# GpSimd negates the means and adds epsilon for the layer norms; the QK projection starts on the rounded rows

### Which function is being tuned?

```python
h = layernorm(concat(class_token, patches @ W + b) + pos) * gamma + beta     # norm 0 in the kernel
n1 = layernorm(h)                                                            # norm 1
q, k, v = rope(n1 @ wq), rope(n1 @ wk), n1 @ wv                              # 12 heads of 16
h = h + softmax(causal(q @ k.T / 4)) @ v @ w_proj
n2 = layernorm(h)                                                            # norm 2
out = h + common_expert(n2) + dropped * unique_expert(n2)                    # routed feed-forward, 4 + 4 experts
# layernorm(x) = (x - mean) / sqrt(var + 1e-5)
```

### Which lines change?

`stats` on VectorE ends with the aggregated mean and variance; the two small operations that follow it (negated mean, variance plus epsilon) are made by GpSimd at the head of `root`, for all three norms. `qk` is split: `qk_heads` makes the eight matmuls that read the rounded rows, waiting for `n1hi_done` alone, and `qk_rests` makes the four that read the rest, after the bank has been read. Both token tiles' heads come before any rest.

```diff
-                def qk(at, t):
-                    if t == 0:
-                        first_image(at, w_ready, 5)
-                        first_image(at, pad_set, 6)
-                        bank_over(pe, at, "N1T")
-                    wait(pe, emb_sum[t], at, 1, 2, IMAGES)
-                    for c in range(2):
-                        mm = split3(pe, q_bank[t][0:T, 0:2 * C], n1t[0][:, c, t * T:(t + 1) * T],
-                                    n1t[1][:, c, t * T:(t + 1) * T], whi[:, c, QK], wlo[:, c, QK], c == 0, c == 1)
-                    mm.then_inc(qk_done[t], 1)
+                def qk_heads(at):
+                    first_image(at, w_ready, 5)
+                    first_image(at, pad_set, 6)
+                    wait(pe, n1hi_done, at, 1, 1)
+                    for t in range(2):
+                        wait(pe, emb_sum[t], at, 1, 2, IMAGES)
+                        for c in range(2):
+                            x_, out_ = n1t[0][:, c, t * T:(t + 1) * T], q_bank[t][0:T, 0:2 * C]
+                            pe.matmul(out_, x_, whi[:, c, QK], start=(c == 0), stop=False, skip_group_check=True)
+                            pe.matmul(out_, x_, wlo[:, c, QK], start=False, stop=False, skip_group_check=True)
+                def qk_rests(at):
+                    bank_over(pe, at, "N1T")
+                    for t in range(2):
+                        for c in range(2):
+                            mm = pe.matmul(q_bank[t][0:T, 0:2 * C], n1t[1][:, c, t * T:(t + 1) * T], whi[:, c, QK],
+                                           start=False, stop=(c == 1), skip_group_check=True)
+                        mm.then_inc(qk_done[t], 1)
...
-                    qk(i(2), 0)
-                    qk(i(2), 1)
+                    qk_heads(i(2))
+                    qk_rests(i(2))
...
                     ins.then_inc(mv_done[n], 1)
-                    wait(dve, mv_done[n], at, 1, 1)
-                    dve.tensor_scalar(neg_mean[n][:], mv[n][:, :, 0], -1.0, None, ALU.mult)
-                    dve.tensor_scalar(var_eps[n][:], mv[n][:, :, 1], EPS, None, ALU.add).then_inc(ve_done[n], 1)
...
                     wait(pool, used_before, at, 1, 0)
+                    wait(pool, mv_done[n], at, 1, 1)
+                    pool.tensor_scalar(neg_mean[n][:], mv[n][:, :, 0], -1.0, None, ALU.mult)
+                    pool.tensor_scalar(var_eps[n][:], mv[n][:, :, 1], EPS, None, ALU.add).then_inc(ve_done[n], 1)
                     wait(pool, ve_done[n], at, 1, 1)
                     pool.tensor_tensor(rstd[n][:], var_eps[n][:], half[:], ALU.pow).then_inc(root_done[n], 1)
```

More of the change, by code:

```diff
@@ L577, in n1_turn @@
                     turn(n1, n1t_done)
-                def qk(at, t):
+                def qk_heads(at):
                     if at is None:
                         return
-                    if t == 0:
-                        first_image(at, w_ready, 5)
-                        first_image(at, pad_set, 6)
-                        bank_over(pe, at, "N1T")
-                    wait(pe, emb_sum[t], at, 1, 2, IMAGES)
-                    for c in range(2):
-                        mm = split3(pe, q_bank[t][0:T, 0:2 * C], n1t[0][:, c, t * T:(t + 1) * T],
-                                    n1t[1][:, c, t * T:(t + 1) * T], whi[:, c, QK], wlo[:, c, QK], c == 0, c == 1)
-                    mm.then_inc(qk_done[t], 1)
+                    first_image(at, w_ready, 5)
[8 more added lines that the diff above has]
+                def qk_rests(at):
+                    if at is None:
+                        return
+                    bank_over(pe, at, "N1T")
[4 more added lines that the diff above has]
+                        mm.then_inc(qk_done[t], 1)
                 def v(at):
```

### Where does the old version spend its time?

The page is one execution under the profiler, slowest core; times in us unless marked ns, Lnnn a source line. Parts: engine busy times, 40 slices in busy tenths (PEclk is TensorE's granted clock), DMA queues, the critical chain, the costliest instruction groups (busy, mean ns, idle before and its releaser), DMA issues. The chain is left out here.

```text
span 2069.5 us, 52707 instructions
## 1 busy us (share of the span) xinstructions
PE 1754.6 (85%) x17731; PEld 1576.4 (76%) x17731; DVE 1494.3 (72%) x3795; ACT 1120.3 (54%) x2261; POOL 1221.7 (59%) x1653
## 2 busy tenths in 40 slices
PE   2689999999999999999999998357889998986874
PEld 2578787778778887888788876247889998976774
DVE  3478888888888888889888974466696664544443
ACT  2256666666666666666666664123456664644433
POOL 3356667777777777777777763401126666543444
PEclk9789999999999999999999995568899999998887
DMA  2345556666666666666666643461223768315350
GB/s 77 111 119 149 143 168 193 183 184 189 195 182 182 190 192 184 183 193 195 185 179 190 195 131 106 148 236 43 61 69 120 252 240 312 127 50 153 62 142 5
DMA packets 156451, 321.62 MB, mean 155 GB/s; under 512 B 40617, under 2 KB 98194, under 8 KB 156204
## 3 DMA queue, kind: packets, MB, share of 16 engines
q1 hardware_dynamic: 130508, 277.68, 44.2%
q0 software_dynamic: 25696, 40.79, 7.5%
HBM read 358.51 MB, written 124.48 MB: 233 GB/s over the span
## 5 line engine op out<-in xcount | busy, mean ns | idle before, releaser
L1062 DVE TENSOR_REDUCE s_row_max<-psum 100x4 f32<-100x800 f32 (+2 forms) x320 | 282.1, 899 | 17.9 <-PE psum L635 16.4
L883 ACT ACTIVATE s_p_k<-psum 100x800 f32<-100x800 f32 (+2 forms) x320 | 240.2, 774 | 79.2 <-PE psum L663 79.2
L1277 POOL TENSOR_TENSOR s_rstd<-s_var_eps,s_minus_half 100x2 f32<-100x2 f32 x192 | 137.2, 715 | 235.2 <-DVE s_var_eps L1007 232.2
L1621 POOL DMA_INDIRECT out_rows<-s_c_y,s_c_idx_out x106 | 107.0, 1009 | 259.6 <-DVE s_c_y L1817 226.5
L177 PE MATMUL psum<-s_wemb_hi,s_x_hi 128*100 128x192 f32 x768 | 205.5, 268 | 36.5 <-DVE s_x_lo L957 34.1
L1312 POOL TENSOR_SCALAR_AFFINE_SELECT s_p_k<-s_p_k 100x400 f32<-100x400 f32 (+2 forms) x320 | 194.1, 617 | 71.1 <-DVE s_xs L994 37.1
L177 PE MATMUL psum<-s_w_hi,s_n1t_hi 128*100 128x384 f32 (+1 forms) x512 | 161.7, 316 | 54.6 <-DVE s_n1t_lo L1026 54.3
L1800 DVE TENSOR_TENSOR s_c_act_lo<-s_c_act,s_c_act_hi 128x512 fp32r<-128x512 f32 x159 | 109.1, 692 | 127.9 <-ACT s_c_act_hi L1775 124.5
L179 PE MATMUL psum<-s_wemb_hi,s_x_lo 128*100 128x192 f32 x768 | 199.8, 260 | 0.0
L178 PE MATMUL psum<-s_wemb_lo,s_x_hi 128*100 128x192 f32 x768 | 199.3, 259 | 0.0
L1706 PE MATMUL psum<-s_c_w,s_c_act_hi 128*128 128x384 f32 x636 | 188.0, 364 | 8.5 <-DVE s_c_y L1817 8.4
(11 more groups left out here) (254 smaller groups left out, 6087.2 us busy)
## 6 DMA issues: line engine op xcount, KB each, us to landing
s_c_w<-w_parts SPq DMA_DIRECT2D x53, 1536.0 KB
s_c_w<-w_parts SPq DMA_DIRECT2D x53, 1152.0 KB
s_x_in<-in_x SPq DMA_DIRECT2D x64, 600.0 KB, 5.7
s_u_w<-w_parts SPq DMA_DIRECT2D x19, 1536.0 KB
s_q_stack<-qk_dram SPq DMA_DIRECT2D x384, 75.0 KB, 2.6
s_k_stack<-qk_dram SPq DMA_DIRECT2D x384, 75.0 KB, 2.6
s_c_rows<-sorted_rows SPq DMA_DIRECT2D x53, 452.0 KB, 3.5
expert_in<-s_packed SPq DMA_DIRECT2D x64, 353.1 KB
```

Source lines behind the costliest of these rows:

```text
L883: ins = act.activation(dst.rearrange("p (s a) q -> p a s q", a=2), t_banks[:, :, at0:at0 + (b - a) * n].rearrange("p a (s q) -> p a s q", ...
L1062: ins = dve.tensor_reduce(rmax[at.u % 2][:, t, 0:HEADS].rearrange("p (a s) -> p a s", a=2)[:, :, a:b], s_banks[:, :, at0:at0 + (b - a) * n ...
L1277: pool.tensor_tensor(rstd[n][:], var_eps[n][:], half[:], ALU.pow).then_inc(root_done[n], 1)
```

### How long did it take before?

| | us |
|---|---|
| median of 3 runs | 2064.91 (2059.41 to 2067.20) |
| the profiled execution, its own time | 2071.33 |
| its span | 2069.5 |

### What was predicted before the run?

The prediction took a loop through VectorE's statistics, GpSimd, TensorE and ScalarE as the bound; 0.2 to 0.26 us a step later at the first root, over 64 images, adds 13 to 17 us: 2079 us, between 2066 and 2087 us.

### What happened to the run time?

Run time went up by 2.2%.

The changed kernel took 2108.7 us (median of 4 runs, 2105.5 to 2109.7) beside 2062.2 us before (now 4 runs): a ratio of 1.0222, 95% interval 1.0193 to 1.0251. It is slower by 46.5 us, about three times the loss that was forecast. The profiled execution after spans 2107.9 us.

A forecast was written before the change was run, and what follows sets the result against it.

The forecast's parts named there:

- A loop through VectorE's statistics, GpSimd's queue, TensorE and ScalarE closes last: Attention step: TensorE's 0.35 us wait for GpSimd's rotated QK was taken to show which loop closes last.
- QK's earlier start is off this loop, so its 0.6 us are not gained: Attention, TensorE: QK starts 0.6 us earlier, then waits longer for GpSimd; if QK closes the loop, about 2027 us.
- Norm 0's operations cost 0.2 to 0.26 us a step: Head of the first root: two GpSimd operations of 0.25 us with hand-overs put the power 0.2 to 0.26 us later.
- The roots of norms 1 and 2 have slack before ScalarE, and so cost nothing: Other two roots in attention: claimed to have slack before ScalarE; only the first root's head was put on the path.
- VectorE, relieved, is not last: VectorE in attention: relieved of about 1.8 us a step including its stalls, it does not close the loop.

### Why the direction was right and the size wrong

The main cause: GpSimd took six small operations in each of 64 pipelined steps while it and ScalarE already carried the loop from one image's norms to the next. With this move alone, and QK left as it was, the kernel took 2111.8 beside 2066.3 us, the whole of the loss. Two parts of the move lengthen the step: norm 0's operations start its power 0.36 us later behind the statistics, and norm 2's shift, late by all that norms 1 and 2 add in the same queue, holds ScalarE back by 0.37 us. The first counts for 64 images, the second for the about 50 images from the point on where GpSimd also issues transfers of sorted rows between the two norms: 41 us. The traces have 40.7 us between the first and the last image; the times differ by 46.5 us, with an interval from 40 to 52 us.

- *A loop through VectorE's statistics, GpSimd's queue, TensorE and ScalarE closes last.* Right. GpSimd ran without a wait from norm 0's power to the rotated QK before the change, and with norm 0's two operations moved alone the step grew from 18.77 to 19.11 us and the kernel by 18 to 20 us.
- *QK's earlier start is off this loop, so its 0.6 us are not gained.* Right in the result: with QK split alone the kernel took 2065.6 beside 2066.3 us. Wrong in the place: TensorE was to wait longer before it turns QK, but that wait stayed at 0.36 us. TensorE lost the time before V, in a new wait of 0.40 us for ScalarE's copy of the turned outputs. That copy stands in ScalarE's queue behind the first normalisation, which waits 2.2 us for GpSimd's shift of norm 0, so it is the same loop by another branch.
- *Norm 0's operations cost 0.2 to 0.26 us a step.* Too small. The trace shows 0.36 us more between statistics and power, 0.78 instead of 0.42 us. Two operations of 0.22 to 0.25 us start 0.31 us apart, and the power 0.31 us behind the second, where VectorE's pair had taken 0.27 us. The forecast's own parts give more than it took: two operations of 0.25 us and two hand-overs like the 0.15 us between VectorE and the power are 0.80 us from the statistics to the power, 0.38 us more than before; it put the power only 0.65 us behind them (at 913.8). The Trainium skill, GPSIMD Engine Reference, section 3.1, gives about 156 ns of dispatch for an instruction of VectorE and says that GpSimd has two software hops for VectorE's one. The rows agree in direction: on two elements per partition VectorE's operation takes 0.16 us, GpSimd's 0.22 us or more.
- *The roots of norms 1 and 2 have slack before ScalarE, and so cost nothing.* This step failed. The slack was real but was taken as if each norm had it to itself. It was 0.71 us for the shift of norm 2, and GpSimd reaches that shift through one queue which also holds norm 1: 0.99 us of new delay gathered there, 0.28 us above the slack, and ScalarE's start behind the hand-over came 0.37 us later. With norm 2 moved alone the kernel took 2067.0 beside 2066.2 us, with norms 0 and 1 moved 2086.0 us, the same as with norm 0 alone, but with norms 1 and 2 moved 2098.1 beside 2066.3 us. Norm 2 is free alone, norm 1 is free beside norm 0, and the two are dear together.
- *VectorE, relieved, is not last.* Right, though it was relieved of less: its busy time fell by 80 us over the kernel, 1.25 us a step where 1.8 us were foreseen, while the time rose by 46.5 us. The Trainium skill, Perfetto Trace Analysis, Optimizing Scalar/DVE Operations, says that work may be moved off VectorE when it is saturated, and warns that between VectorE and GpSimd it might not help, because they share a read port. The outcome agrees with the warning, but not through the port: VectorE was 88% busy from 800 to 1000 us and yet idled 0.9 us in each step for ScalarE's rounded rows, and what cost time was GpSimd's longer queue.

The part of the sum that was missing is thus the 0.37 us that ScalarE waits longer before norm 2, 18 us in 50 steps, and 0.10 to 0.16 us of norm 0, 6 to 10 us. Added to the 13 to 17 us of the forecast they make about 41 us, at the lower end of what was measured (46.5 us, 40 to 52 us).

### What carries over to other kernels?

In a software-pipelined kernel, write for each hand-over how long its consumer arrives after it, and compare that slack with everything added ahead of it in the same engine's queue, not with the one operation in question: delays in one queue add up until the next wait for data resets them. Read the slack where that queue is full: here the first steps, in which GpSimd issued no transfers yet, would have shown norms 1 and 2 as free. An engine with idle time (GpSimd was 77% busy from 800 to 1000 us before) can still carry the loop when it runs gap-free between two waits. A piece that starts earlier gains only if the next pieces in its queue are not held by the same loop; look for the first of them that would begin to wait.

### What did the runs show of the hardware?

- TensorE's clock fell behind longer gaps. With norms 1 and 2 moved, it idled 1.36 to 1.72 us before the 11 QK of 44 that then ran at a granted clock near 0.5; 13 further gaps from 1.34 us on were followed by QK at full speed, so the gap alone did not decide. With the move alone and the old QK it was 7 of 43, behind gaps of 1.34 to 1.75 us; 14 further gaps from 1.34 us on were followed by QK at full speed. In the kernel before (gaps up to 1.0 us) and in the full change, where QK starts on the rounded rows (gaps up to 1.19 us), there was none. So in these traces the split of QK spared TensorE the slow stretches, but they cost little there: with the move alone a step with a slow QK took 19.65 us and the others 19.51 us, 1 us over all seven, and the ratios with and without the split are 1.0222 and 1.0225. With norms 1 and 2 moved a slow QK cost 0.45 us. The Trainium skill, Perfetto Trace Analysis, Matmul Optimizations, says that matmuls should run back to back in batches because the engine scales its power with its utilisation; the rows agree in that the slow stretches came only behind long gaps.
- VectorE's 2-element operation on the variances took 1.12 us for norm 1 in the kernel before, and ended with GpSimd's mask (1.09 us) that had started 0.02 us after it; elsewhere it took 0.16 us. In the timeline of the kernel before:

```profile
921.28 1.12 DVE L1007 TENSOR_SCALAR s_var_eps<-s_mv 100x2 f32<-100x2 f32 x1
```

```profile
921.30 1.09 POOL L1312 TENSOR_SCALAR_AFFINE_SELECT s_p_k<-s_p_k 100x1000 f32<-100x1000 f32 x1
```

The Trainium skill, SBUF — State Buffer, section Who interferes with whom, says that a `tensor_scalar` of VectorE can enter a two-port mode, and that in it VectorE and GpSimd exclude each other for a whole instruction, whichever issues first. No row shows the mode; the durations agree, although by their starts VectorE was first. The move took this stall away and won nothing by it, as VectorE then waited 0.56 us for ScalarE in its place.
